# Reordering a fused attention and tree feed-forward kernel: roots first, later splits, f's leaf products behind all units

**Trace summary.** One profiled execution on the slowest core, in us unless ns is written; L12 is line 12 of the kernel. 1 busy time (PEld: TensorE's weight loads), 2 busy tenths in 40 slices (PEclk: granted clock), 3 DMA queues, 4 the chain that ended last, 5 costly groups with the idle time before them and its releaser, 6 DMA issues.

```text
span 154.8 us, 2559 instructions; the slowest of 8 cores (147.4 to 154.8 us)
## 1 busy us (share of the span) xinstructions
PE 126.6 (82%) x757; PEld 83.7 (54%) x759; DVE 98.7 (64%) x529; ACT 88.5 (57%) x228; POOL 58.3 (38%) x65
## 2 busy tenths in 40 slices
PE   5599679597957419999979999799887996668994
PEld 1046443443431217778657766568784553426993
DVE  1552144828727759778799999977827757963312
ACT  2524762431992642766689876875805793589100
POOL 7310360373814507558949386080000540005000
PEclk9999999857995555799999999999999999655699
DMA  3959999999999995399899958000000099920001
GB/s 88 254 120 249 243 291 353 329 329 339 329 332 365 331 350 201 64 294 243 277 273 342 287 205 290 0 4 0 2 0 0 13 290 272 425 126 4 0 0 34
DMA packets 8093, 30.76 MB, mean 199 GB/s; under 512 B 992, under 2 KB 4624, under 8 KB 5008
## 3 DMA queue, kind: packets, MB, share of 16 engines
q0 software_dynamic: 3456, 26.05, 51.1%
q1 hardware_dynamic: 3888, 4.24, 10.5%
q10 hardware_dynamic: 736, 0.31, 0.7%
HBM read 30.44 MB, written 0.16 MB: 198 GB/s over the span
## 4 chain that ended last, share of the span: by engine, by line
DVE 36%; PE 34%; ACT 15%; DMA 8%; issue 5%; SPq 1%; ACTq 0%; DVEq 0%
DVE g L361 14%; PE ps L801 7%; PE ps L917 7%; DVE ps L376 6%; DVE g L398 6%; DMA g<-in_w1b,idx 5%; PE ps L717 4%; ACT g L609 3%; ACT pT L590 3%; DMA tab_s<-in_table 3%; PE ps L768 2%; ACT leafT L542 2%; PE ps L677 2%; PE ps L760 2%; DVE g L436 2%
## 5 line engine op out<-in xcount | busy, mean ns | idle before, releaser
L578 ACT ACTIVATE pt<-ps,nmax 128x512 f32<-128x512 f32 x32 | 22.0, 686 | 26.3 <-DVE nmax L376 26.2
L361 DVE CUSTOM_DVE_ANT_0 g<-g,ps 128x128 f32<-128x128 f32 x160 | 35.0, 281 | 0.0
L246 POOL TENSOR_TENSOR g<-g,act_h 128x1280 f32<-128x1280 f32 (+1 forms) x11 | 23.2, 2109 | 15.3 <-ACT act_h L663 14.5
L768 PE MATMUL ps<-cst,pt 128*128 128x128 f32 x136 | 25.3, 315 | 1.0 <-ACT pt L578 1.0
L227 POOL DMA_INDIRECT g<-in_w1b,idx x12 | 12.7, 1057 | 35.2 <-DVE idx L340 33.2
L590 ACT ACTIVATE pT<-ps 128x512 f32<-128x512 f32 x32 | 19.0, 593 | 10.5 <-PE ps L768 10.4
L376 DVE CUSTOM_DVE_ANT_0 ps<-ps,strip 128x512 f32<-128x512 f32 x32 | 22.2, 694 | 3.7 <-PE ps L760 3.6
L760 PE MATMUL ps<-ks,qs 32*128 32x512 f32 x32 | 16.9, 532 | 8.5 <-ACT pt L578 8.4
L801 PE MATMUL ps<-cst,g 128*128 128x128 f32 x132 | 18.9, 297 | 5.5 <-DVE ks L345 5.5
L768 PEld LDWEIGHTS ps<-cst,pt 128*128 128x128 f32 x136 | 16.5, 156 | 11.3 <-issue 8.8
L609 ACT ACTIVATE g<-g,act_h 128x128 f32<-128x128 f32 x72 | 22.3, 397 | 0.2
(11 more groups left out here) (128 smaller groups left out, 152.8 us busy)
## 6 DMA issues: line engine op xcount, KB each, us to landing
strip<-bias_t SPq DMA_DIRECT2D x2, 1240.0 KB, 10.4
nodes<-in_nw SPq DMA_DIRECT2D x1, 384.0 KB, 5.7
wk_s<-in_wk SPq DMA_DIRECT2D x1, 256.0 KB, 4.3
wq_s<-in_wq SPq DMA_DIRECT2D x1, 256.0 KB, 4.8
g<-in_w1b,idx POOLq DMA_INDIRECT x12, 10.6
g<-in_w2b,idx POOLq DMA_INDIRECT x12, 12.2
cst<-in_cf SPq DMA_DIRECT2D x1, 130.0 KB, 4.1
cbt<-in_cb ACTq DMA_DIRECT2D x1, 128.5 KB, 4.3
```

What stands on the lines that cost most here:

```text
L246: G.tensor_tensor(w, w, act_h[:, n, first:first + count].unsqueeze(2).to_broadcast([P, count, P]), ALU.mult).then_inc(S["mul2"], 1)
L361: last = V.tensor_tensor_reduce(out=w[:, k, :], in0=w[:, k, :], in1=rows, scale=1.0, scalar=0.0, op0=ALU.mult, op1=ALU.add, accum_out=hid[ ...
L578: A.activation(pt[:, r % 2, :], bank(SB_[r % 2]), ACT.Exp, scale=-1.0, bias=nmax[:, r:r + 1], accum_out=den[:, qt, h:h + 1]).then_inc(S["e ...
L768: last = T.transpose(quarter(TB[r % 2], k), pt[:, r % 2, k * P:(k + 1) * P], ident)
```

**Starting point.**

- time, median of 3: 156.23 us (156.08 to 156.3)
- profiled execution: time 156.56 us, span 154.8 us on its slowest core
- spans of the cores: 147.4 to 154.8 us
- busy: PE 126.6, DVE 98.7, ACT 88.5, POOL 58.3 us
- DVE busy, 25 to 40 us: 8.97 of 15 us; DMA share 1.00; granted clock 0.77
- 40 to 60 us: 12.42 of 20 us; DMA share 0.98; clock 0.68
- 60 to 80 us: 16.28 of 20 us; DMA share 0.77; clock 0.90
- 80 to 100 us: 20.00 of 20 us; DMA share 0.70; clock 1.00
- 135 to 142 us: PE busy 5.16 of 7 us; clock 0.50
- 142 to 150 us: PE busy 8.00 of 8 us; clock 0.75

**Computes.**

```python
xn = layernorm(x)                                # x: (4, 512, 128)
out = x + attention(xn) + ffn(xn)
# attention: 16 heads of 8, scores * 8**-0.5 + relative bias, softmax, values, projection + b_proj

def fff(x, nw, nb, w1, b1, w2, b2, act):         # 8 levels, 256 leaves of width 16
    node = 0
    for _ in range(8):
        logit = (x * nw[node]).sum(-1) + nb[node]
        node = 2 * node + 1 + (logit > 0)
    leaf = node - 255
    h = act(einsum('bsd,bsdl->bsl', x, w1[leaf]) + b1[leaf])
    return einsum('bsl,bsld->bsd', h, w2[leaf]) + b2[leaf]

def ffn(x):
    z = (x - mean(x)) / sqrt(std(x, ddof=1) + 1e-5)
    q, k, v = (fff(z, *tree, relu) for tree in (tree_q, tree_k, tree_v))
    y = z + softmax(q @ k.T / sqrt(128)) @ v
    return y + fff(y, *tree_f, gelu)
```

**Change tried.** At the start, the two small loads (`nbs`, `cbt`) go from ScalarE's queue to SyncE's, ScalarE takes its square roots before the table's copy, and the fill of the bias strip comes after the rows. The first scores go ahead of k's path products, and keys of group 1, k's leaves, and v's decision shift by part of a slot to one slot. The second half of keys and queries goes from slots 3 to 6 to slots 10 to 15, behind the leaf products of the slot on VectorE. For the last early tile the value products of the first three key tiles go ahead of its folds. Behind it, all units go ahead of f's leaf products; VectorE takes the copies of odd rings above 25 from ScalarE, y's rows are copied to PSUM, GpSimd takes 10 units of the products of f's first tile, VectorE 10 of the second with a join, and the projection goes ahead of all folds, with idle products around it.

```diff
+QUERIES_AT, KEYS_2_AT, KEYS_3_AT = 10, 12, 14
+def by_vector(r):
+
+    return r > LEAF_END + 2 and r % 2 == 1
...
-            for i in range(QT):
-                pool.wait_ge(S["g_act"], i + 1)
-                products(EARLY_TILES + i, LW // 2, LW // 2 - ACT_UNITS)
+            pool.wait_ge(S["g_act"], 1)
+            products(EARLY_TILES, 0, POOL_UNITS)
...
             decide("k")
-            keys_rest(1)
             dve.wait_ge(S["rows_ok"], 1)
...
-                if s == 0:
+                if s == 1:
                     numbers("k")
-                if s == 1:
+                if s == 2:
+                    keys_rest(1)
                     decide("v")
-                if s == 3:
+                if s == 4:
                     numbers("v")
-                if s == 4:
-                    keys_rest(2)
-                if s == 5:
-                    queries_rest(1)
-                if s == 6:
-                    keys_rest(3)
                 for n in range(EARLY_TILES):
                     mine = [k for tile, k in leaf_columns(s) if tile == n]
                     if mine:
                         leaf_in(n, mine[0], len(mine), quarter(ROWS_B, n - FIRST[tree_of(n)]))
+                if s == QUERIES_AT + 1:
+                    queries_rest(1)
+                if s == KEYS_2_AT + 1:
+                    keys_rest(2)
+                if s == KEYS_3_AT + 1:
+                    keys_rest(3)
...
-            for s in range(LEAF_END + 3, RINGS):
-                slot(s)
-                if s == LEAF_END + 3:
+            for s in range(LEAF_END + 4, RINGS + 1):
+                if s < RINGS:
+                    slot(s)
+                if by_vector(s - 1):
+                    dve.wait_ge(S["tp"], s)
+                    u = unit_at(s - 1)
+                    dve.wait_ge(S["pv"], u // QT - 1)
+                    V.tensor_copy(pT[:, u // QT % 2, :, u % QT, :], bank(TB[(s - 1) % 2]).rearrange("p (k q) -> p k q", q=P)
+                                  ).then_inc(S["tpv"], 1)
...
-                if s >= RINGS - 4:
-                    i, part = divmod(s - (RINGS - 4), 2)
-                    leaf_in(EARLY_TILES + i, part * LW // 2, LW // 2, y[:, i, :])
-                    if part:
-                        add_b1(EARLY_TILES + i)
...
-            first_products(0)
             dve.wait_ge(S["ex"], RINGS)
             V.reciprocal(den[:], den[:]).then_inc(S["rden"], 1)
+            dve.wait_ge(S["yrow"], 1)
+            leaf_in(EARLY_TILES, 0, LW, quarter(ROWS_B, 0))
+            add_b1(EARLY_TILES)
             dve.wait_ge(S["turned"], NG)
             dve.wait_ge(S["rden"], 2)
...
-            first_products(1)
+            n = TILES - 1
+            leaf_in(n, 0, LW, quarter(ROWS_B, 1))
+            add_b1(n)
             dve.wait_ge(S["proj"], 1)
             then(V.tensor_tensor(acc[:, 0:QT], acc[:, 0:QT], quarter(PRB, 0, QT).rearrange("p (t c) -> p t c", c=P), ALU.add))
+            dve.wait_ge(S["g_act"], 2)
+            dve.wait_ge(G2[n % BUFS], 16 * (n // BUFS + 1))
+            then(scale_units(n, 0, LAST_PARTS))
+            g = g2[n % BUFS]
+            V.tensor_tensor(g[:, 0:half], g[:, 0:half], g[:, half:2 * half], ALU.add).then_inc(S["mul1"], 1)
...
             A.activation(warm[:, 0:1], nc.const_aps.tensor(1.0, (P, 1), F32), ACT.Sqrt)
-            act.wait_ge(S["d_far"], 16)
-            fill(0)
-            act.wait_ge(S["tab_ps"], 1)
-            A.activation(rel, ps[0:H, TAB_B, 0:VARIED], ACT.Copy, scale=-1.0).then_inc(S["tab_sb"], 1)
-            act.wait_ge(S["tab_sb"], 1)
-            act.dma_start(bias_t, rel).then_inc(S["d_b"], 16)
             act.wait_ge(S["rt_in"], 1)
...
-            leaves("k")
-            keys_high(1)
+            act.wait_ge(S["d_far"], 16)
+            fill(0)
...
-            FILL_AT = {3: 1, 8: 2, 13: 3}
+            FILL_AT = {4: 1, 7: 2, 16: 3}
...
-                if s == 4:
+                if s == QUERIES_AT + 1:
+                    queries_high(1)
+                if s == KEYS_2_AT + 1:
                     keys_high(2)
-                if s == 5:
-                    queries_high(1)
-                if s == 6:
+                if s == KEYS_3_AT + 1:
                     keys_high(3)
...
-            keep_busy(WARM_B, 5)
+            keep_busy(WARM_B, 14)
             pe.wait_ge(S["d_t"], 32)
             T.matmul(ps[0:H, TAB_B, 0:VARIED], tab_s[:], onehot_s, start=True, stop=True).then_inc(S["tab_ps"], 1)
-            keep_busy(WARM_B, 8)
...
+            second_values(range(KT - 1))
+            pe.wait_ge(G2[n % BUFS], 16 * (n // BUFS + 1))
+            fold_blocks(n, target, [LW], LW, None)
+            pe.wait_ge(S["scaled"], n + 1)
+            fold_blocks(n, target, range(LAST_PARTS, LW), LW, None)
+            pe.wait_ge(S["joined"], EARLY_TILES)
+            fold_blocks(n, target, range(LAST_PARTS // 2), LW, LAST_PARTS // 2 - 1).then_inc(S["fold"], 1)
+            transposes(LEAF_END)
+            pe.wait_ge(S["v2_last"], 1)
+            second_values(range(KT - 1, KT))
...
+            keep_busy(RB[0], 2)
+            turn_back(NG - 1)
...
+            keep_busy(RB[0], 8)
             pe.wait_ge(S["attT_sb"], 1)
             pe.wait_ge(S["d_w"], 32)
             for i in range(QT):
                 last = T.matmul(quarter(PRB, i), attT[:, i * P:(i + 1) * P], wp_s[:], start=True, stop=True)
             last.then_inc(S["proj"], 1)
+            keep_busy(RB[1], 8)
+            pe.wait_ge(S["idx_sb"], 4)
+            pe.wait_ge(S["scaled"], EARLY_TILES + 1)
+            f_fold(0, [LW] + list(range(POOL_UNITS, LW)))
+            pe.wait_ge(S["mul2"], LAST_EARLY + 1)
+            f_fold(0, range(POOL_UNITS), POOL_UNITS - 1).then_inc(S["f_fold"], 1)
             pe.wait_ge(S["scaled"], EARLY_TILES + 2)
-            f_fold(1, range(POOL_UNITS, LW)).then_inc(S["f_fold"], 1)
+            f_fold(1, [LW] + list(range(POOL_UNITS, LW)))
+            pe.wait_ge(S["mul1"], 1)
+            f_fold(1, range(LAST_PARTS // 2), LAST_PARTS // 2 - 1).then_inc(S["f_fold"], 1)
```

More of the change, by code:

```diff
@@ L161, in build @@
         WARM_B = 7
[L162 to L165, removed]
+        LOGIT = {"k": ((2, 0), (3, 0)), "v": ((7, 0), (4, 0)), "f": ((6, 0), (7, 0))}
+        PATH = {"q": ((4, 0), (4, NQ)), "k": ((7, 0), (4, 0)), "v": ((7, 0), (6, 0)), "f": ((6, 0), (7, 0))}
+        ID_B = {"q": 6, "k": 4, "v": 7, "f": 6}
+        KB, QB, VB = (7, 6, 6, 6), (0, 6), 3
         SB_, TB, OB = (0, 1), (2, 3), 4
@@ L168, in build @@
         LAST_B = 7
-        YB, YTB, ATB, PRB, RB = (6, 5), 7, 5, 6, (7, 0)
+        YB, YTB, ATB, PRB, RB = (6, 5), 7, 2, 3, (7, 6)
         S = {n: ctx.enter_context(nc.semaphore(n)) for n in (
@@ L173, in build @@
             "rt_out ln_c ln_d ln_r ln_xn ln_xn2 zeroed nbd_ok nbq_ps nbq_sb xc_ps xc_sb xnT_ps xnT_sb xn2T_ps xn2T_sb "
-            "rows_ok logit bit path leaf id_ps idx_sb k_ps q_ps v_ps k_high q_high k_split q_split v_sb sc mx ex tp tpc "
+            "rows_ok logit bit path leaf id_ps idx_sb k_ps q_ps v_ps k_high q_high k_split q_split v_sb sc mx ex tp tpc tpv yrow "
             "pv rmat o4_sb turned rden norm attT_ps attT_sb proj red biased biased_v hid_ok hid_last mul1 mul2 scaled joined fold f_fold "
@@ L202, in _ @@
             sp.dma_start(cst[:], cf).then_inc(S["d_c"], 16)
+            sp.dma_start(nbs[:], nb).then_inc(S["d_nb"], 16)
             sp.dma_start(nodes[:, 0], nw[:, 0]).then_inc(S["d_nq"], 16)
+            sp.dma_start(cbt[:], cb).then_inc(S["d_cb"], 16)
             sp.dma_start(wk_s[:], wk).then_inc(S["d_wk"], 16)
@@ L448, in _ @@
             row_max(LEAF_END)
+            row_max(LEAF_END + 1)
             dve.wait_ge(S["ex"], SECOND_AT + QT)
@@ L459, in _ @@
             V.tensor_copy(yT[:], quarter(YTB, 0, QT)).then_inc(S["yT_sb"], 1)
[L460 removed]
+            row_max(LEAF_END + 2)
             decide("f")
[L462 removed]
+            row_max(LEAF_END + 3)
             numbers("f")
[L464 to L466 removed]
+            for s in range(LEAF_END + 4, RINGS + 1):
[7 more added lines that the diff above has]
+                                  ).then_inc(S["tpv"], 1)
+                if s == LEAF_END + 4:
                     dve.wait_ge(S["d_w"], 32)
@@ L527, in _ @@
             A.activation(st[:, 4, :], st[:, 3, :], ACT.Sqrt, bias=eps[:, 0:1]).then_inc(S["rt_out"], 1)
+            act.wait_ge(S["tab_ps"], 1)
+            A.activation(rel, ps[0:H, TAB_B, 0:VARIED], ACT.Copy, scale=-1.0).then_inc(S["tab_sb"], 1)
+            act.wait_ge(S["tab_sb"], 1)
+            act.dma_start(bias_t, rel).then_inc(S["d_b"], 16)
             act.wait_ge(S["xc_ps"], 1)
@@ L581, in keys_first @@
             def keys_first(r):
+                if by_vector(r):
+                    return
                 u = unit_at(r)
@@ L622, in slot @@
                 if s == 0:
+                    leaves("k")
                     act.wait_ge(S["v_ps"], 1)
@@ L626, in slot @@
```

(102 more changed lines are left out.)

8 lines of the change are left out of this document (removed).

**After the run.** New time over old: 1.0169, so slower.

The kernel with the change takes 159.34 us (median of 6 executions, 157.16 to 161.6); beside them the kernel before took 156.25 us. The ratio is 1.0169, with a 95% interval of 1.011 to 1.0229: slower by 1.7%. The profiled execution is the fastest of the six (157.16 us); its slowest core took 155.0 us, where the slowest before took 154.8, so the profile shows only a part of the loss. What it does show is how much single cores differ: 149.4 to 155.0 us.

What follows compares the result with a forecast made beforehand. Bounds in turn: VectorE's waits on ScalarE and TensorE, VectorE itself from 75 to 108 us, then a chain of gather, leaf products and folds. Sum: 156.2 - 3 - 6 + 2 - 2 - 3 = 144.2 us, range 138 to 151.

Steps and rivals of the forecast that it cites:

- Start: Up to slot 0: ScalarE's roots before fill and table copy, group 1 keys and index copies out of the way; 3 us won.
- Slots 1 to 7: First attention's early slots: VectorE's waits for keys, queries and v's logits shrink, partly replaced by gather waits; 6 us won.
- The price of the moved splits: Slots 11 to 15: three splits of about 0.75 us come back where VectorE has little idle time; 2 us lost.
- Last early tile: Before y: twelve value products go before the folds, which stood in sequence ahead of y; 2 us won.
- End: After f's numbers: eight units fill the gather, f's products start later, folds mostly finish behind tile 11's products; net 3 us won.
- the sentence on the other side: Whole kernel: gathers eat the early gain, idle products and folds run at low clock, full-slot splits cost; 158 us, slower 0.06.

**Why the prediction was wrong.**

It forecast 144.2 us; the kernel takes 159.34 us, 3.1 us more than before instead of 12 less. The main cause is in the end of the kernel. Behind f's leaf numbers the change makes nearly everything wait for TensorE, first with eight units in a row (one head of the first attention with 128 queries each), then with 16 idle products (nobody reads their result) and all folds behind the attention's normalisation, and in a part of the cores at the low clock. The end of the change alone, on the kernel before, took 162.09 us against 156.26; the change with the end of before took 155.83. Idle products put where TensorE waits, and two instead of 16 around the projection, kept it at full clock and gave 153.42 us: 5.9 us less than the change, and 1.3% faster than before.

Step by step, in the order of the forecast; slots are the steps of the first attention's loop, and y is the result of the second attention, which f's tree needs.

- Start, forecast 3 us won by slot 0 (roots ahead of the fill, keys and index copies out of the way): right in mechanism and low in size. Slot 0 comes 5.2 us earlier on the mean of the cores; with the start of the change alone, roots first and keys unmoved, it came 2.8 us earlier.
- Slots 1 to 7, forecast 6 us won with the second half's splits out of slots 4 to 6: it was 3.7 us (8.9 us at slot 7, less the 5.2). The two terms together are almost exact, 8.9 against 9, because their errors cancel; that is luck.
- The price of the moved splits, forecast 2 us lost: this term was mis-sized, and with it the early gain was carried forward as if nothing else bounded the stretch. The 8.9 us at slot 7 were 7.1 at slot 12, 3.0 at slot 16 and 2.1 at y. Two bounds took them. Up to slot 12 it was the gathers, which the prediction named only as a reason to take a little off: VectorE waited 12.2 us for them, 5.3 of these between slots 7 and 12, where it had waited for none, and the DMA engines were full from 14 to 93 us. DMA busy shares of 1.00 and 0.98 before slot 7 said that there was little slack; on core 4 the pause at 58 to 66 us was most of it. From slot 12 to 16 it was the splits themselves: this stretch took 14.2 us instead of 10.1, without any wait for a gather. VectorE had been busy there without a pause, and now did 1.4 us more work and waited 2.7 us for ScalarE's half of the splits, the same kind of wait that the change had taken out of slots 4 to 6. With the start alone the kernel took 155.80 us, with the moved splits too (and the end of before) 155.83: the moved splits won nothing that lasted.
- Last early tile, forecast 2 us won by twelve value products ahead of its folds: nothing. On core 4 the time from VectorE's join to y was 4.4 us before and is 5.1 us now. ScalarE copies v first and scales its six parts after that, until 108.5 us; the twelve value products, which wait for v, fill the same time (106.87 to 108.47 us), and all 24 fold products stand behind both (108.47 to 111.34 us).
- End, forecast 3 us won by filling the wait for f's gather with eight units and running f's products and folds behind them: 2.2 us lost on the mean of the cores (35.1 us from f's numbers to the end, 32.9 before), and the worst core took 39.3 us, where the worst before took 34.3. Three steps failed here.
- First, the units were costed at 1.3 to 1.4 us of TensorE each, which is right at 2.4 GHz: 1.30 us measured. At 1.2 GHz it is 2.28 us. Cores with a low clock there took 16.7 to 17.0 us from f's numbers to the last exp, the others 12.3 to 12.7. Before, the low clock was there as well, but from 127 to 138 us on, under the last units, paced by VectorE's leaf products (0.28 us each at either clock), and under the folds. The program ends with its slowest core, so it is enough that some cores meet this in each execution: over the six executions of the change the slowest core took 157.2 us on the mean, at a mean granted clock of 0.84 to 0.88, and the slowest of the cores with 0.90 or more took 152.9. The low clock was known from the kernel before (granted clock 0.50 at 135 to 142 us and 0.75 at 142 to 150) and was put into the sentence on the other side, not into the sum. The Trainium skill, "TensorE: Matmul & The Clock Gate", Part 1, gives the same two levels, 1.2 and 2.4 GHz, and says that the engine's activity releases the higher one; the trace has both levels, and the run with idle products ahead of TensorE's waits has the higher one from 110 to 146 us on all cores.
- Second, the folds were said to finish mostly behind tile 11's products. TensorE works in its program's order, and they stand behind normalisation, projection and idle products. Tile 10's parts were ready at 142.3 us and no fold began before 146.0; 58 products then took 6.49 us by themselves. The Trainium skill's same page, section The mechanism, says that matrix products start and end strictly in the order of the program; the trace agrees. The normalisation itself stands behind the 16 leaf products of f's first tile on VectorE: it began at 139.6 us on core 4, and the last value that it needs from TensorE was there at 138.6. What that order costs beyond this 1 us was not tried.
- Third, the 16 idle products were seen only as products at a low clock in the sentence for the other side. They took 4.5 us of the chain on core 4, 3.5 us even at full clock. Without them the kernel took 157.13 us, 2.2 us less, but the clock then fell behind the normalisation on all eight cores (folds of 7.5 to 8.9 us instead of 6.5), and the spread was 153.36 to 162.58 us.

Against the forecast the kernel lost 6.9 us up to y (2.1 won instead of 9) and 5.2 us from f's numbers on (2.2 lost instead of 3 won); the other 3.0 us of the miss of 15.1 lie in how far the slowest core and the usual execution stand from this mean. The end by itself was not forecast badly: with the clock kept and two idle products instead of 16 around the projection it took 30.2 us, 2.7 less than before.

The sentence on the other side (gathers eat the early gain, TensorE idles and then folds at the low clock, 158 us) was nearly what came, with two differences: the low clock was dearest under the units, not under the folds, and the splits in full slots took more of the early gain than the gathers did behind slot 7. Its chance of 0.06 was far too small for what the profile showed of clock and DMA engines.

How the 5.9 us split is less sure. About 2.2 us go with the idle products on the chain and 3.7 with the clock, if the kernel without them is taken at its median. Its two fastest executions, 153.36 and 154.9 us, need nothing from the clock: in the one that was profiled the cores with the low clock happened to have f's numbers early. What made the clock fall on some cores and not on others of the same execution stays open.

**What to carry to other kernels.**

A gain at one slot is worth no more than the next bound allows: before adding local gains, look for the stream that is already full (here the DMA engines) and how long its pauses are. When work is put in a row to fill a wait, cost it at the engine's lower clock too, and take the slowest core: with the order of before, in which VectorE's products pace a part of the end, an early low clock cost about 2.7 us (34.8 to 35.5 against 32.3 to 32.6 us from f's numbers to the end), and with the units in one row on TensorE 7.5 us (39.2 us on the two cores that had the low clock nearly throughout, 31.7 on the two that never had it). Work moved out of a slot takes its waits along: the splits waited for ScalarE in their new place too, in slots where VectorE had no time to give. Idle products that keep the clock belong ahead of waits, where TensorE has nothing to do, and have to be shorter than the wait; two long ones ahead of each unit's transposes kept the clock too and cost 1.9 us by the last exp. Behind the last wait they cost what they take, less what the folds behind them gain by the clock.

**What was not expected of the hardware.**

Idle products in other places, more of them in all, made the kernel 5.9 us faster, and the spread of the executions narrower: 4.4 us with the change, 1.5 us with the clock held, 9.2 us without the 16 around the projection.

With the gathers earlier, the DMA engines moved less at the start. On core 4 from 15 to 21 us, with q's gathers issued from 14.8 us while the bias strip was loading from 11.7 us on, the DMA engines were nearly as busy as before, but moved less:

```profile
15.00:17.00 2.00, 0.77 (x3) 0.49 (x3) 0.00 (x0) 1.09 (x4) 1.70 (x2) 1.00 0.83 110
17.00:19.00 2.00, 1.64 (x9) 1.07 (x7) 0.32 (x1) 1.35 (x3) 1.39 (x3) 1.00 0.96 181
19.00:21.00 2.00, 1.48 (x4) 0.68 (x4) 2.00 (x4) 2.00 (x6) 0.72 (x1) 1.00 0.96 192
```

The last two numbers are DMA share and GB/s; before they were 0.97 and 184, 0.85 and 280, 1.00 and 294. On the mean of the eight cores they moved 170 GB/s in these 6 us and 211 before, though not the same mix of transfers: before, the first gather was issued at 17.8 us. The first gather is on the chain with 12.06 us. The second half of the strip landed 30.3 to 39.8 us after its issue on the cores whose landing was recorded; before it was 29.9 to 33.0 us on four cores, but 12.0 and 11.2 on cores 4 and 6. The Trainium skill's "DMA: Bandwidth & Descriptors", section Queues, rings and completion order, says that a DMA engine takes its queues in turn, packet by packet; a landing held up by the gathers' packets fits that, but neither it nor the lower rate was tried by itself.

The kernel with only its start and middle changed lost 1.2 us in an end of which no instruction had changed (34.1 us against 32.9), and the low stretch of the clock began in it at 112 to 127 us instead of 127 to 138.
